# An audio tower on one core: first tile loaded whole, filter set-up moved to the third tile, normalisation folded into centred weights

## The edit

1. The first tile's x comes as one transfer (16 KB a row), and is transposed whole before most of its convolution; the second four quads no longer wait for a transfer of their own.
2. On ScalarE, `magnitude` and `decay` move from tile 1 to tile 2 (after its first quad, and after its seventh); on VectorE, `inverse_magnitude` moves from after the maxima of tile 0 to after those of tile 2. `maxima(0)` goes ahead of `centre(0)`.
3. The seven small weights are loaded ahead of tile 2's x; `conv_out` and the evacuation of the last convolution go ahead of `std(1)`.
4. `w_block` and `CB` have the mean over their input features subtracted, so raw h is transposed in place of the normalised one, and 1/std is applied after the product. The filter's input is normalised from h directly.
5. Late orders on PE are changed: the block of pair 1 before most of its neighbour's MLP, the filter of pair 1 between pieces of the second MLP product, the last linear layer of pair 0 within the first MLP product of pair 1; fewer filler transposes (`stay_warm`).

```diff
-            return 16 * (i + 1 + (2 if half == 1 and i == TILES - 1 else 0))
+            if half == 0:
+                return 16 * (i + 1)
+            return 16 * (i + (2 if i == TILES - 1 else 0))
...
             load_conv_w(0)
-            load_x(0, 0)
-            load_x(0, 1)
+            sp.dma_start(x_in[:, :, :], bass.AP(tensor=a['x'].tensor, offset=0,
+                                                ap=[[NFRAME * D, SEQ], [KB * D, NB], [1, KB * D]])).then_inc(x_in_half[0], 16)
             load_conv_w(1)
-            for i in range(1, TILES - 1):
-                load_next_x(i)
-            sp.dma_start(proj_raw[:, :, :], a['L0_tok_proj_w'].rearrange("(o p) i -> p o i", p=P)).then_inc(raw_in, 16)
-            sp.dma_start(wblk[:, :, :], a['L0_ffn_w_block'].rearrange("(c p) e -> p c e", p=P)).then_inc(raw_in, 16)
-
+            load_next_x(1)
             sp.wait_ge(w_T, 16)
...
                 sp.dma_start(small_raw[:, j, :, :], a[name].rearrange("(o p) i -> p o i", p=P)).then_inc(raw_in, 16)
+            load_next_x(2)
+            sp.dma_start(proj_raw[:, :, :], a['L0_tok_proj_w'].rearrange("(o p) i -> p o i", p=P)).then_inc(raw_in, 16)
+            sp.dma_start(wblk[:, :, :], a['L0_ffn_w_block'].rearrange("(c p) e -> p c e", p=P)).then_inc(raw_in, 16)
             load_next_x(TILES - 1)
...
             nc.gpsimd.memset(eps[:, :], EPS)
+            nc.gpsimd.memset(eps_sq[:, :], EPS * EPS)
             step(nc.gpsimd.memset(ident2[:, :], 0.0))
...
                 diagonals(dh)
+            nc.gpsimd.memset(average[:, :], 1.0 / D).then_inc(average_made, 1)
             pool.wait_ge(max_done, TILES)
...
             columns()
-            tile_a(1, ((0, magnitude), (2, decay), (3, lambda: square(0, 0)), (4, lambda: square(0, 1))))
-            for i in range(2, TILES):
-                tile_a(i, ((1, lambda: conv_out(i - 2)), (3, lambda: square(i - 1, 0)), (5, lambda: square(i - 1, 1))))
+            tile_a(1, ((3, lambda: square(0, 0)), (5, lambda: square(0, 1))))
+            tile_a(2, ((0, magnitude), (1, lambda: conv_out(0)), (3, lambda: square(1, 0)), (5, lambda: square(1, 1)), (6, decay)))
+            tile_a(3, ((1, lambda: conv_out(1)), (3, lambda: square(2, 0)), (5, lambda: square(2, 1))))
             small_out(0)
...
             square(TILES - 1, 1)
+            conv_out(TILES - 1)
+            conv_comb_out(1)
             std(1)
...
             def gelu(pr):
-                preload(ACT.Gelu_apprx_tanh)
+
                 act.wait_ge(blk_done, pr + 1)
-                nc.scalar.activation(g_act[:, 2 * pr:2 * pr + 2, :], psA[:, 2 + pr, :].rearrange("p (t f) -> p t f", t=2),
-                                     ACT.Gelu_apprx_tanh).then_inc(gelu_done, 1)
+                act.wait_ge(ln_rs[pr], LN_FFN + 1)
+                for t in (2 * pr, 2 * pr + 1):
+                    last = nc.scalar.activation(g_act[:, t, :], psA[:, 2 + pr, (t % 2) * D:(t % 2 + 1) * D],
+                                                ACT.Gelu_apprx_tanh, scale=rs[:, t:t + 1])
+                last.then_inc(gelu_done, 1)
...
-                act.wait_ge(uvar_step, 2 * pr + 2)
-                nc.scalar.activation(usd[:, 2 * pr:2 * pr + 2], uvar[:, 2 * pr:2 * pr + 2], ACT.Sqrt, bias=eps[:, 0:1]).then_inc(usd_made, 1)
+                act.wait_ge(ln_mv[pr], 2 * LN_L1 + 2)
+                nc.scalar.activation(usd[:, 2 * pr:2 * pr + 2], mv[:, 2 * pr:2 * pr + 2, 1], ACT.Sqrt,
+                                     scale=1.0 + EPS, bias=eps_sq[:, 0:1]).then_inc(usd_made, 1)
...
             ln_sqrt(LN_TOK, 0)
-            conv_out(TILES - 1)
-            conv_comb_out(1)
             ln_sqrt(LN_ATTN, 0)
...
                 if n == 7:
+                    preload(ACT.Gelu_apprx_tanh)
                     gelu(0)
...
                     evac_T(T_FFN, 0)
+            u_sqrt(0)
             ln_sqrt(LN_L1, 0)
-            u_sqrt(0)
             evac_T(T_SPIRAL, 0, 'L1_attn_ln_gamma', 'L1_attn_ln_beta')
...
             evac_T(T_MLP, 0, 'L1_attn_ln_gamma', 'L1_attn_ln_beta')
+            evac_T(T_FFN, 1)
             ln_sqrt(LN_FFN, 1)
+            preload(ACT.Gelu_apprx_tanh)
+            gelu(1)
             preload(ACT.Silu)
-            silu(0, 0)
-            evac_T(T_FFN, 1)
-            for c in range(1, FC):
+            for c in range(FC):
                 silu(0, c)
-            gelu(1)
             preload(ACT.Sqrt)
+            u_sqrt(1)
             ln_sqrt(LN_L1, 1)
-            u_sqrt(1)
             evac_T(T_SPIRAL, 1, 'L1_attn_ln_gamma', 'L1_attn_ln_beta')
+            filtered(1)
+            ln_sqrt(LN_MLP, 1)
+            evac_T(T_MLP, 1, 'L1_attn_ln_gamma', 'L1_attn_ln_beta')
             ln_sqrt(LN_CB, 0)
-            filtered(1)
             evac_T(T_CB, 0)
-            ln_sqrt(LN_MLP, 1)
             preload(ACT.Silu)
-            evac_T(T_MLP, 1, 'L1_attn_ln_gamma', 'L1_attn_ln_beta')
             for c in range(FC):
...
                 t = 2 + n
-                act.wait_ge(ln_mv[1], 2 * LN_CB + n + 1)
-                nc.scalar.activation(sd[:, t:t + 1], mv[:, t, 1:2], ACT.Sqrt, bias=eps[:, 0:1]).then_inc(ln_sd[1], 1)
                 act.wait_ge(trans_done[1], T_CB + n + 1)
...
                                      ACT.Copy).then_inc(trans_evac[1], 1)
+                act.wait_ge(ln_mv[1], 2 * LN_CB + n + 1)
+                nc.scalar.activation(sd[:, t:t + 1], mv[:, t, 1:2], ACT.Sqrt, bias=eps[:, 0:1]).then_inc(ln_sd[1], 1)
...
                 if i == 0:
+                    maxima(0)
                     dve.wait_ge(w_T, 16)
                 centre(i, summed)
-                maxima(i)
-                if i == 0:
+                if i > 0:
+                    maxima(i)
+                if i == 2:
                     inverse_magnitude()
...
-            def l1_norm(pr):
-                normalise(LN_L1, pr, h, u)
-
-                part = slice(2 * pr, 2 * pr + 2)
-                V.scalar_tensor_tensor(out=uvar[:, part], in0=mv[:, part, 1], scalar=1.0, in1=rs[:, part],
-                                       op0=ALU.mult, op1=ALU.mult).then_inc(uvar_step, 1)
-                dve.wait_ge(uvar_step, 2 * pr + 1)
-                V.tensor_tensor(out=uvar[:, part], in0=uvar[:, part], in1=rs[:, part], op=ALU.mult).then_inc(uvar_step, 1)
-
             def u_norm(pr):
+
                 part = slice(2 * pr, 2 * pr + 2)
...
                 dve.wait_ge(urs_made, pr + 1)
-                dve.wait_ge(ln_out[pr], LN_L1)
                 for t in (2 * pr, 2 * pr + 1):
-                    last = V.tensor_scalar(y[:, t, :], u[:, t, :], urs[:, t:t + 1], None, ALU.mult)
+                    last = V.tensor_scalar(y[:, t, :], h[:, t, :], mv[:, t, 0:1], urs[:, t:t + 1], ALU.subtract, ALU.mult)
                 last.then_inc(un_made, 1)
+
+            def l1_norm(pr):
+                normalise(LN_L1, pr, h, u)
+
+            def centre_weights():
+
+                dve.wait_ge(w_mean, 1)
+                for j, w in enumerate((wblk, cbT)):
+                    V.tensor_tensor(out=w[:, :, :], in0=w[:, :, :], in1=psB[:, 2, j * D:(j + 1) * D].unsqueeze(1).to_broadcast([P, DH, D]),
+                                    op=ALU.subtract).then_inc(w_centred, 1)
...
                 dve.wait_ge(cb_done, pr + 1)
-                V.tensor_tensor(out=pair(y, pr), in0=bank2(psA[:, 2 + pr, :]), in1=row2('L1_ffn_SCB'), op=ALU.mult).then_inc(cb_scaled, 1)
+                rstd(LN_CB, pr)
+                for t in (2 * pr, 2 * pr + 1):
+                    last = V.scalar_tensor_tensor(out=y[:, t, :], in0=psA[:, 2 + pr, (t % 2) * D:(t % 2 + 1) * D], scalar=rs[:, t:t + 1],
+                                                  in1=R['L1_ffn_SCB'], op0=ALU.mult, op1=ALU.mult)
+                last.then_inc(cb_scaled, 1)
                 dve.wait_ge(cb_scaled, pr + 1)
...
                     ffn_residual(0)
+                    u_norm(0)
                     l1_norm(0)
-                    u_norm(0)
                 if n >= 1:
...
                     spread_queries(n + 1)
+                if n == 1:
+                    centre_weights()
             own_sequence(STEPS - 1)
...
             ffn_residual(1)
+            u_norm(1)
             l1_norm(1)
-            u_norm(1)
-            mlp_residual(0)
-            normalise(LN_CB, 0, h, u)
             spiral_residual(1)
             normalise(LN_MLP, 1, y, u)
+            mlp_residual(0)
             cb_residual(0)
...
                 V.reciprocal(rs[:, t:t + 1], sd[:, t:t + 1]).then_inc(ln_rs[1], 1)
-                dve.wait_ge(ln_rs[1], LN_CB + n + 1)
-                V.tensor_scalar(u[:, t, :], h[:, t, :], mv[:, t, 0:1], rs[:, t:t + 1], ALU.subtract, ALU.mult).then_inc(ln_out[1], 1)
             for t in (2, 3):
                 dve.wait_ge(cb_done, t)
-                V.tensor_tensor(out=y[:, t, :], in0=tail_cb(t)[:, 0:D], in1=R['L1_ffn_SCB'], op=ALU.mult).then_inc(cb_scaled, 1)
+                dve.wait_ge(ln_rs[1], LN_CB + t - 1)
```

(74 more changed lines are left out.)

## The program it belongs to

```python
blocks = pad(x).reshape(64, 8, 16, 256)
conv_out = einsum('bnkd,odk->bno', blocks, conv_w) + conv_b
std_pool = sqrt(((blocks - blocks.mean(2)) ** 2).sum(2) / 15)
max_pool = blocks.max(2)
h = concat([conv_out, std_pool, max_pool]) @ proj_w.T + proj_b
h = layernorm(h) * ln_g + ln_b + pos_table[:8]
# linear attention of 16 heads over the 8 tokens of a sequence
out = y1*g1 + y2*g2 + y3*g3 + y4*g4          # from q, k1, k2, v1, v2
h = h + layernorm(out) @ Wo.T + bo
# 6 of 8 tokens go through a block, chosen by a router score
n = layernorm(h);  s = n @ w_router
h = h + where(rank(s) < 6, gelu(n @ w_block), n)
# a filter over 8 time steps, made of powers of a complex number per feature
x = layernorm(h);  f = spiral_conv(layernorm(x), phazor...) + x
h = h + f + silu(layernorm(f) @ w1 + b1) @ w2 + b2
h = h + layernorm(h) @ (CB * SCB / 127).T + bias
```

## Where the time went without the edit

| what | value |
|---|---|
| time, median of 3 | 265.67 us (265.65 to 266.59) |
| the profiled execution, its span | 265.74 us, 264.0 us |
| granted TensorE clock, mean | 0.981 |
| busy: PE, VectorE, ScalarE, GpSimd | 232.8, 182.0, 118.4, 90.6 us |
| chain that ended last | PE 39%, VectorE 38%, ScalarE 9%, issue 6%, DMA 5%, GpSimd 2% |
| first transposes of x start; last weights evacuation of the front ends | 14.66 us; 31.68 us |
| tile 0: second ScalarE square ends, VectorE's sum of squares starts | 43.86 us; 43.90 us |
| small column operations of GpSimd with VectorE idle; beside it | 0.15 to 0.20 us; up to 2.24 us |
| one of the 16 diagonals, shortest, median, longest | 597, 1358, 4515 ns |
| pair 0: statistics of the block's output end; its second normalised form is done | 193.61 us; 197.88 us |
| pair 1: the same two | 224.78 us; 229.05 us |
| the MLP's first weights on pair 1 start | 242.67 us |

### Its profile

The page is one execution under the profiler, slowest core; times in us unless marked ns, Lnnn a source line. Parts: engine busy times, 40 slices in busy tenths (PEclk is TensorE's granted clock), DMA queues, the critical chain, the costliest instruction groups (busy, mean ns, idle before and its releaser), DMA issues.

```text
span 264.0 us, 3691 instructions
## 1 busy us (share of the span) xinstructions
PE 232.8 (88%) x1393; PEld 201.1 (76%) x1393; DVE 182.0 (69%) x371; ACT 118.4 (45%) x214; POOL 90.6 (34%) x113
## 2 busy tenths in 40 slices
PE   7679996997999998499898899997969899599994
PEld 7568985885888887385557799986959788397872
DVE  1402894999999999949767678798986643546033
ACT  1324769354364560310853487722622458215521
POOL 5000158999993006002893447000030100303010
PEclk9979999999999999689999999999999999999999
DMA  7999729998868000000000000000000000001001
GB/s 261 265 275 307 169 65 206 294 309 199 171 120 295 25 0 0 0 2 0 0 0 0 2 0 4 0 0 2 1 0 4 0 0 2 0 0 40 2 0 40
DMA packets 8694, 20.20 MB, mean 77 GB/s; under 512 B 1238, under 2 KB 6629, under 8 KB 7142
## 3 DMA queue, kind: packets, MB, share of 16 engines
q1 hardware_dynamic: 8647, 19.96, 28.4%
q10 hardware_dynamic: 30, 0.02, 0.0%
HBM read 19.44 MB, written 0.52 MB: 76 GB/s over the span
## 4 chain that ended last, share of the span: by engine, by line
PE 39%; DVE 38%; ACT 9%; issue 6%; DMA 5%; POOL 2%; SPq 0%; ACTq 0%; DVEq 0%
DVE region_raw L786 7%; DVE kx L800 5%; DMA region_x<-in_x 5%; DVE kx L786 4%; PE psA L1459 4%; DVE comb L950 4%; PE psA L1389 3%; PE psA L1224 3%; PE psA L1476 3%; PE psB L1428 3%; PE psB L1389 3%; PE psB L1476 3%; DVE region_raw L834 3%; PE psA L1273 3%; PE psA L1551 3%
## 5 line engine op out<-in xcount | busy, mean ns | idle before, releaser
L1224 PE MATMUL psA<-region_wT,region_xT 128*128 128x256 f32 x256 | 63.1, 385 | 0.2 <-ACT region_xT L524 0.2
L1224 PEld LDWEIGHTS psA<-region_wT,region_xT 128*128 128x128 f32 x256 | 46.3, 193 | 5.3 <-ACT region_xT L524 0.6
L385 POOL TENSOR_SCALAR diagF<-ident,filt 128x128 f32<-128x128 f32 x16 | 29.0, 1829 | 0.1
L800 DVE TENSOR_TENSOR kx<-region_xT 128x1024 f32<-128x1024 f32 x16 | 19.1, 1230 | 12.8 <-ACT region_xT L524 12.8
L524 ACT ACTIVATE region_xT<-psB 128x512 f32<-128x512 f32 (+3 forms) x36 | 18.0, 542 | 21.0 <-PE psB L1212 21.0
L1212 PE MATMUL psB<-ident,region_x 128*128 128x128 f32 x128 | 19.8, 280 | 7.3 <-DMA region_x<-in_x 7.3
L1212 PEld LDWEIGHTS psB<-ident,region_x 128*128 128x128 f32 x128 | 16.1, 143 | 11.1 <-DMA region_x<-in_x 8.1
L786 DVE TENSOR_TENSOR region_raw<-region_raw 128x2048 f32<-128x2048 f32 (+2 forms) x12 | 17.4, 1447 | 4.0 <-ACT region_raw L537 3.7
L537 ACT ACTIVATE region_raw<-region_raw 128x2048 f32<-128x2048 f32 x8 | 15.3, 1910 | 10.6 <-DVE region_raw L834 10.6
L950 DVE STREAM_TRANSPOSE comb<-region_wT 32x128 f32<-32x128 f32 x64 | 19.3, 302 | 0.8
L834 DVE SCALAR_TENSOR_TENSOR region_raw<-blocksum,region_xT 128x2048 f32<-128x2048 f32 x8 | 18.2, 2319 | 1.2 <-PE psB L1194 1.1
(11 more groups left out here) (188 smaller groups left out, 469.4 us busy)
## 6 DMA issues: line engine op xcount, KB each, us to landing
region_x<-in_x SPq DMA_DIRECT2D x7, 1024.0 KB, 10.0
region_raw<-in_L_tok_conv_w SPq DMA_DIRECT2D x4, 1024.0 KB, 13.1
region_x<-in_L_attn_w SPq DMA_DIRECT2D x2, 1024.0 KB, 6.2
region_x<-in_x SPq DMA_DIRECT2D x1, 960.0 KB
proj_space<-in_L_tok_proj_w SPq DMA_DIRECT2D x1, 768.0 KB, 9.2
region_raw<-in_L_attn_Wk SPq DMA_DIRECT2D x2, 256.0 KB, 9.5
region_raw<-in_L_attn_Wv SPq DMA_DIRECT2D x2, 256.0 KB, 9.3
wblk<-in_L_ffn_w_block SPq DMA_DIRECT2D x1, 256.0 KB, 9.3
```

Of the source, the lines that this page charges most:

```text
L385: last = nc.gpsimd.tensor_scalar(diagF[:, dh, t, :], ident[:, :], filt[:, t, dh:dh + 1], None, ALU.mult)
L800: made = tree(V.tensor_tensor(out=buf[:, 4 * half:4 * half + 4, :], in0=xT[:, i % 2, k:k + 4, :], in1=xT[:, i % 2, k + 4:k + 8, :], op=op))
L1224: last = M(psA[:, i % 2, 0:D], xT[:, i % 2, 2 * q + k, dh * P:(dh + 1) * P], wT[:, 2 * q + k, dh, :], start=(q == 0 and k == 0 and dh == 0 ...
```

## Forecast, written ahead of the run

VectorE was taken to bound the kernel up to about 108 us, the chain through all engines after it. From 265.7 us, 10.3 us of loss and 8.7 us of gains gave 267.3 us, range 260.0 to 273.0.

## Measured

Change in run time: +2.1%.

The changed kernel took 271.55 us (median of 4, 270.66 to 272.92) against 266.06 us of the kernel before beside it: ratio 1.0209, 95% interval 1.0169 to 1.025. The profiled execution took 271.0 us, its span is 269.3 us (before 265.74 and 264.0), and the mean granted clock 0.961 (before 0.981). Where one execution of a run fell into the chip's slower state, at a lower granted clock, it is given apart and left out of the median.

The account below looks back on a forecast made before the run.

Parts of the forecast that it names:

- The wait: Pair 0's token norm, begun at 109.1 us before, waits for GpSimd's position sum near 120 us: 11 us late.
- GpSimd's stretch beside VectorE: GpSimd's filter work slows while VectorE works: powers end near 99 us, five diagonals by 108.5, eleven more by 115.
- The slack and the clock: At pair 0's transposes 2.2 us of slack leaves 8.8 us of loss; idling TensorE's slow second projection tile adds 1.5 us.
- The front: First load and tiles: whole load delays transposes, ScalarE is freed of the magnitude; together a gain of 0.5 us.
- The late gains: Behind the wait: 3.0 us at pair 0's filter input, 3.5 us from reordered serial end, 1.7 us in the tail.
- the filter input of pair 0: Without the normalised detour, pair 0's filter input is ready 3.0 us sooner.
- the new order: Pair 1's block and filter leave the serial end, pair 0's last linear layer enters it: 3.5 us gained.
- the tail: At the kernel's end raw h is transposed: 1.7 us gained.
- The way named for the other side: GpSimd, without VectorE beside it, finishes by about 113 us, norm 4 us late: 259.5 us; faster by over 0.5%: 0.28.

## Looking back

### Why the prediction was right

The main cause of the slower time is one 0.16 us operation, the inverse of the filter's magnitude, which VectorE now makes after the maxima of tile 2 and not of tile 0. GpSimd waits for it, starts to build the filter 43 us later, and only then makes the position sum that the token norm of pair 0 needs. VectorE stood still for 10.89 us, from 109.5 to 120.4 us. With the filter set-up alone put back the changed kernel took 262.38 us and not 271.55; with that one operation alone made late, the kernel before took 274.46 us and not 265.8.

- **The wait.** Forecast: the position sum is ready near 120 us and the norm 11 us late. Measured: 120.39 us and 10.89 us. That the wait is one of order on GpSimd is shown by the run in which VectorE made the sum itself, with the filter as late as ever: 264.24 us.
- **GpSimd's stretch beside VectorE.** The filter is made of a row of small operations (the powers) and 16 larger ones (the diagonals). Forecast: powers from 82.4 to 99 us, five diagonals beside VectorE, eleven alone at 0.6 us. Measured: powers from 83.4 to 106.2 us, then all 16 diagonals in 9.72 us with a median of 0.596 us. The split was wrong, the powers suffering more and the diagonals less. That the two errors cancelled and the sum came at 120 us as forecast was luck. Powers made in a moment when VectorE was waiting took 0.19 to 0.20 us each; beside VectorE up to 2.35 us. With the inverse one tile later than before (266.44 us), the powers began 14.8 us sooner than in the changed kernel and the sum came 3.8 us sooner: starting early beside a busy neighbour gave little back. The Trainium skill, "SBUF — State Buffer", section "Who interferes with whom", says that the two engines share a pair of ports, that an operation of VectorE with two inputs in SBUF contends with one of GpSimd that reads SBUF, and that in VectorE's two-port modes whoever issues first holds the pair for the whole instruction and blocks the other. The trace agrees with the first: `mag` of GpSimd (0.20 us alone) began at 83.49 us and ended at 85.51; VectorE's two-input sum beside it ran from 83.19 to 85.46 us.

```profile
83.19 2.27 DVE L797 TENSOR_TENSOR region_raw<-region_raw 128x2048 f32<-128x2048 f32 x1
83.49 2.02 POOL L402 TENSOR_TENSOR mag<-mag 128x2 f32<-128x2 f32 x1
```

In the other direction, in the run in which VectorE made the sum itself, a VectorE scaling began at 117.55 us and took 3.92 us while GpSimd zeroed a buffer from 117.57 to 121.19; which mode it ran in the trace does not show. What seems to count is the length of the operations on VectorE, and not only its busy share: in that run VectorE was busy with short operations for 9.00 us beside the 16 diagonals, and they took 10.46 us. That the length is the reason is read from these rows and was not tried by itself.
- **The slack and the clock.** Forecast: of 11 us of wait 8.8 us reach the transposes, as these had 2.2 us of slack, and 1.5 us more come from a slow projection. Measured: 9.2 us, of which 0.9 us were there before the wait, so 8.3 us, and behind them 0.5 us for slower transposes and 1.4 us for the projection (4.19 against 2.76 us). PE had been busy 2.10 of 15.2 us, and the granted clock showed 1.2 GHz in part of the stretch. With no wait the projection took 2.76 us.
- **The front.** Forecast: the late first load and the freed ScalarE together gain 0.5 us. Measured: a loss of 0.9 us at the end of the tiles. The two parts are larger and opposite. The first load and its order of transposes put back besides the set-up brought 262.38 to 258.19 us, so they cost 4.2 us; with the late set-up the tiles ended 2.0 us sooner than without. The prediction gave the pair 0.5 us without working out how far the delay of the first transposes (14.66 to 18.93 us) reaches; it reached VectorE's first sum of squares, which began at 45.90 us in place of 43.90.
- **The weights' centring** was left out of the sum. It takes 1.3 us on VectorE in the attention (0.69 and 0.60 us), right ahead of an operation that PE waits for, and the attention as a whole took 1.4 us longer. That the one is the cause of the other is read from the chain of waits; no run left the centring out.
- **The late gains.** Forecast: 3.0 us at the filter input of pair 0, 3.5 us by the new order, 1.7 us in the tail. Measured: 2.9 us, 3.9 us (9.7 late at the filter of pair 0, 5.8 at the second MLP product of pair 1), and 0.5 us. These are differences between the two traces; no run took the parts of the late change one by one. The tail was over-sized: from the last residual of the MLP on VectorE to the end it took 3.7 us in place of 5.1, but that residual began 0.9 us later behind the start of its product than before. ScalarE now copies the transposed half before it takes the square root, and the residual, whose product PE ended at 262.52 us, stood behind that root until 263.46.

Sum: the span grew by 11.14 us up to the attention and 1.42 in it, and 7.29 came back behind it: 5.27 us. The forecast's net was 1.6 us (267.3 us in all). Its range of 13 us (260.0 to 273.0) held 271.55 us, but near the upper end, as three terms were all sized too kindly: the front by 1.4 us, the centring by 1.4 us, the tail by 1.2 us (the new order gave 0.4 us more than forecast).

The way named for the other side, in which GpSimd ends by 113 us and the kernel takes 259.5 us, failed on the powers: they ended at 106.2 us, and the 16 diagonals and the zeroing behind them took 9.72 and 3.62 us even with VectorE idle for most of the time.

Without the late set-up and the whole first load the change is a clear gain: with the set-up and the first load both put back the kernel took 258.19 us, 0.972 of the kernel before.

### What to carry to other kernels

When a small operation is moved later on one engine, follow it through the engine that waits for it to the last thing that this engine does in order; here a 0.16 us reciprocal held back an unrelated sum behind 36 us of filter work and zeroing. Put short work that others wait for ahead of long work that nobody needs soon, or give it to the engine that waits. Ask of a transfer that is made larger what its first byte is needed for: here the first transposes began 4 to 5 us later with the whole tile in one transfer, and the kernel took 4.2 us longer, as VectorE's whole row of work hung on them.

### What the runs showed of the hardware

- The same 16 GpSimd operations (128x128) took from 9.72 us (changed kernel, VectorE busy for 3.20 us beside them) to 28.98 us (before, VectorE busy for 28.50 us). Between them lie 10.46 us with VectorE busy for 9.00 us in short operations, 19.85 us with 16.61 us (set-up and first load back) and 21.89 us with 21.44 us (inverse one tile later than before). The shortest single one took 0.594 us, the longest 4.516.
- VectorE also suffers: two scalings, 0.75 us together elsewhere, took 4.34 us beside GpSimd's zeroing. The first of them ended at 121.47 us, 0.3 us after the last of four zeroings in a row (121.19 us): it did not get in between them.
- In the two kernels with the filter set-up back in its place, PE's clock fell at the filter product of pair 0: it took 6.44 us, against 4.78 us in the changed kernel and 4.81 us before, and the granted clock of the stretch around it (195 to 207 us) was 0.86, against 1.00 before. PE was busy 8.73 of these 12 us in the run with the set-up back alone and 10.32 us with the first load back as well, against 8.96 us before, where the clock held. Whether the removed filler transposes would have kept the clock up was not tried.
- The landing of the first x varies between executions: the same loads let PE begin at 13.42, 13.91 and 14.66 us, and the single whole load at 18.44, 18.82, 18.93 and 19.16 us.
